# A four-layer graph network on one core: one gathered tile of each body of 56 is fetched row by row by SyncE and ScalarE

## What was changed

In layers 2 and 3 the last tile (RJ = 3) of group 6 (RC) of every body is no longer gathered by POOL. Its 128 rows are fetched by 128 DMAs of one row each: SP issues 96, in six portions of 16 between its window loads, and ACT issues 32, in four portions of 8 behind the windows 1 to 4. The row numbers come through a small load of a column of `src_cols` into one partition (`row_i`) and from there into registers, without a runtime check of their bounds. SP's index load for the second half of a body moves from the body's start to slot 5. PE waits for the 128 rows beside the group's three gathers. The very last tile of each layer is gathered with 42 rows instead of 128.

```diff
+ROWS, RC, RJ = (1, 2), 6, 3
+SP_ROWS, ACT_ROWS = 16, 8
+SP_SLOTS, ACT_SLOTS = range(0, 6), range(1, 5)
+ACT_FROM = SP_ROWS * len(SP_SLOTS)
+LAST = E - (NBR * TB - 1) * P
+        row_i = sb("row_i", [1, 2, P], i32)
+        def landed(l, c, i, last=0):
+            each = [TB - (k in ROWS and c == RC) for k in range(LAYERS)]
+            tiles = sum(each[:l]) * (FULL + (c < REST)) + each[l] * (i + (1 - last))
+            return 16 * tiles
+        def row_indices(eng, name, k, n, at):
+                eng.dma_start(row_i[0:1, k, at.start:at.stop], d["src_cols"][at.start:at.stop, bass.ds((n * BODY + RC) * TB + RJ, 1)].rearrange(
+                    "p a -> a p")).then_inc(row_idx[name], 16)
+        def fetch_rows(eng, k, l, at):
+            eng.sem_inc(s_junk["loads" if k == 0 else "act"], 1)
+            _, regs = nc.values_load_multi_w_load_instructions(
+                row_i[0:1, k, at.start:at.stop], engines=(eng.engine,), min_val=0, max_val=N - 1,
+                skip_runtime_bounds_check_because="a source is a node, as it is for the indirect gathers")
+            for r, reg in zip(at, regs):
+                eng.dma_start(ring[r:r + 1, RC, RJ, :], tables[l][bass.ds(reg, 1), :]).then_inc(rows_landed[l], 16)
...
                     for j in range(TB):
+                        if l in ROWS and (c, j) == (RC, RJ):
+                            continue
                         k = (c % PIECE) * TB + j
+                        n = LAST if isinstance(i, int) and (i, c, j) == (FULL, REST - 1, TB - 1) else P
                         g.indirect_dma_start(
-                            out=ring[:, c, j, :], out_offset=None, in_=tables[l][:, :],
-                            in_offset=bass.IndirectOffsetOnAxis(ap=idx[:, p, k:k + 1], axis=0)).then_inc(gathered[c], 16)
+                            out=ring[0:n, c, j, :], out_offset=None, in_=tables[l][:, :],
+                            in_offset=bass.IndirectOffsetOnAxis(ap=idx[0:n, p, k:k + 1], axis=0)).then_inc(gathered[c], 16)
...
+                def layer12(l, i, ks, following):
+                    for slot in range(SLOTS):
+                        if slot % 5 == 0 and not (isinstance(i, int) and i == 0):
+                            indices12(l, i, slot // 5)
+                        if FEW_ and slot < ks:
                             rows_in(l, i * SLOTS + slot, slot)
+                        if slot not in SP_SLOTS:
+                            continue
+                        if slot == SP_SLOTS[0]:
+                            eng.wait_ge(row_idx["sp"], 16 * ((l - ROWS[0]) * IT + i + 1))
+                            eng.wait_ge(mm[l], after(i * BODY + RC - BODY + 1))
+                        fetch_rows(eng, 0, l, range((slot - SP_SLOTS[0]) * SP_ROWS, (slot - SP_SLOTS[0] + 1) * SP_ROWS))
+                    if following:
+                        row_indices(eng, "sp", 0, i + 1, sp_rows)
...
+                def fetch(l, i, slots):
+                    for slot in slots:
+                        if slot == ACT_SLOTS[0]:
+                            when(row_idx["act"], 16 * ((l - ROWS[0]) * IT + i + 1), eng, "act")
+                            when(mm[l], after(i * BODY + RC - BODY + 1), eng, "act")
+                        at = ACT_FROM + (slot - ACT_SLOTS[0]) * ACT_ROWS
+                        fetch_rows(eng, 1, l, range(at, at + ACT_ROWS))
...
                             for slot in range(count):
                                 finish(l, i * SLOTS + slot, slot)
+                                if count == SLOTS and slot in ACT_SLOTS:
+                                    fetch(l, i + 1, (slot,))
+                                if count == SLOTS and slot == 0:
+                                    row_indices(eng, "act", 1, i + 1, act_rows)
...
-                            when(gathered[c], 16 * TB * uses(l, c, i), eng, "pe")
+                            when(gathered[c], landed(l, c, i), eng, "pe")
+                            if c == RC:
+                                when(rows_landed[l], 16 * P * (i + 1), eng, "pe")
```

More of the change, by code:

```diff
@@ L50 @@
 BASES = (7, 2, 3, 4)
+ROWS, RC, RJ = (1, 2), 6, 3
+SP_ROWS, ACT_ROWS = 16, 8
+SP_SLOTS, ACT_SLOTS = range(0, 6), range(1, 5)
+ACT_FROM = SP_ROWS * len(SP_SLOTS)
+assert ACT_FROM + ACT_ROWS * len(ACT_SLOTS) == P
+LAST = E - (NBR * TB - 1) * P
+assert 1 < LAST <= P
 UROWS = 2 * NCOL - -(-TILES * 3 * UC // 2)
@@ L251, in program @@
         gathered = [sem(f"gathered{b}") for b in range(BODY)]
+        row_idx = {n: sem("row_idx_" + n) for n in ("sp", "act")}
+        rows_landed = {l: sem(f"rows_landed{l}") for l in ROWS}
         ea_in = [sem(f"ea_in{k}") for k in range(2)]
@@ L305, in uses @@
             return l * (FULL + (c < REST)) + i + 1
+        def landed(l, c, i, last=0):
[3 more added lines that the diff above has]
+        def row_indices(eng, name, k, n, at):
+            with nc.allow_non_contiguous_dma(reason="a tile's indices to one partition"):
+                eng.dma_start(row_i[0:1, k, at.start:at.stop], d["src_cols"][at.start:at.stop, bass.ds((n * BODY + RC) * TB + RJ, 1)].rearrange(
[7 more added lines that the diff above has]
+                eng.dma_start(ring[r:r + 1, RC, RJ, :], tables[l][bass.ds(reg, 1), :]).then_inc(rows_landed[l], 16)
         def before(i, c, lag):
@@ L902, in layer3 @@
                     if has(i, c, 0):
-                        eng.wait_ge(gathered[c], 16 * TB * uses(3, c, i))
+                        eng.wait_ge(gathered[c], landed(3, c, i))
                         eng.wait_ge(pre, after(n + 1))
@@ L1009, in load_idx @@
                     for c in range(p * PIECE, (p + 1) * PIECE):
-                        eng.wait_ge(gathered[c], 16 * TB * (uses(l, c, i) - 1))
+                        eng.wait_ge(gathered[c], landed(l, c, i, 1))
                 load(idx[:, p, :], d["src_cols"][:, bass.ds((2 * i + p) * ST, ST)], idx_ready[p])
@@ L1107, in run @@
                 eng.wait_ge(p_stored, 16 * NC)
[L1109 to L1118, removed]
-                            rows_in(l, i * SLOTS + slot, slot)
@@ L1121, in run, with indices12 @@
-                for l in (1, 2):
-                    layer12(l, 0, 0)
-                    if l == 2:
+                def indices12(l, i, p):
+                    load_idx(l, i, p)
+                    if l == 2:
+                        if not (isinstance(i, int) and i == 0):
+                            eng.wait_ge(onehot[2], after((2 * i + p - 1) * PIECE))
+                        load(wr[:, p, :], d["weight_cols"][:, bass.ds((2 * i + p) * ST, ST)], wt_in[p])
+                sp_rows = range(0, ACT_FROM)
@@ L1124, in run @@
+                for l in (1, 2):
+                    row_indices(eng, "sp", 0, 0, sp_rows)
+                    if l == 1:
+                        eng.wait_ge(h_stored, 16 * 2 * NC)
+                    else:
+                        for p in range(2):
+                            indices12(2, 0, p)
                         eng.wait_ge(tables_ready, 1)
-                    if FEW_:
-                        for slot in range(SLOTS):
-                            rows_in(l, slot, slot)
+                    layer12(l, 0, SLOTS, True)
@@ L1128, in run @@
                     with eng.Fori(1, FULL) as i:
-                        layer12(l, i, SLOTS)
-                    layer12(l, FULL, FN_FEW - FULL * SLOTS)
+                        layer12(l, i, SLOTS, True)
+                    layer12(l, FULL, FN_FEW - FULL * SLOTS, False)
                     if not FEW_:
@@ L1306, in finish @@
                     put(b_table[at, :], fab[:, b, F:], m["out"])
+                act_rows = range(ACT_FROM, P)
+                def fetch(l, i, slots):
[5 more added lines that the diff above has]
+                        fetch_rows(eng, 1, l, range(at, at + ACT_ROWS))
                 for l in (1, 2):
+                    row_indices(eng, "act", 1, 0, act_rows)
+                    if l == 1:
+                        eng.wait_ge(h_stored, 16 * 2 * NC)
+                    fetch(l, 0, ACT_SLOTS)
                     if FEW_:
@@ L1317, in run @@
                     else:
+                        with eng.Fori(0, FULL) as i:
+                            row_indices(eng, "act", 1, i + 1, act_rows)
+                            fetch(l, i + 1, ACT_SLOTS)
                         all_windows(eng, lambda k, slot, base: finish(l, k, slot, base))
```

## The program it belongs to

```python
h = jnp.maximum(_layernorm(x, axis=-1), 0.0)
x = x + _L0_gnn_ref(h, edge_index, edge_attr_10, ...)   # layer 1: attention over edges
h = jnp.maximum(_layernorm(x, axis=-1), 0.0)
x = x + _L1_gnn_ref(h, W_neigh, W_self, b_self, src, dst)
#   agg = segment_sum(feat[src], dst); out = feat @ W_self + b + (agg / deg) @ W_neigh
h = jnp.maximum(_layernorm(x, axis=-1), 0.0)
x = x + _L2_gnn_ref(h, edge_index, edge_weight, W, b)
#   features = 0.95 * segment_sum(x[src] * w[:, None], dst); out = (x + features + 0.05 * x) @ W + b
h = jnp.maximum(_layernorm(x, axis=-1), 0.0)
x = x + _L3_gnn_ref(h, edge_attr_32, W1, b1, ...)       # layer 4: an MLP over edges
```

## The kernel as it stood

| what | value |
|---|---|
| median of 3 runs (lowest, highest) | 8327.11 us (8325.26, 8328.5) |
| profiled execution: its own time | 8325.92 us |
| its span in the profile | 8323.8 us |
| PE busy | 6117.9 us (73%) |
| POOL busy | 6146.1 us (74%) |
| DVE busy | 3869.4 us (46%) |
| ACT busy | 1759.6 us (21%) |

### Profiler output for the unedited kernel

The page is one execution under the profiler, slowest core; times in us unless marked ns, Lnnn a source line. Parts: engine busy times, 40 slices in busy tenths (PEclk is TensorE's granted clock), DMA queues, the critical chain, the costliest instruction groups (busy, mean ns, idle before and its releaser), DMA issues.

```text
span 8323.8 us, 172504 instructions
## 1 busy us (share of the span) xinstructions
PE 6117.9 (73%) x30516; PEld 5020.8 (60%) x30516; DVE 3869.4 (46%) x16230; ACT 1759.6 (21%) x5996; POOL 6146.1 (74%) x6457
## 2 busy tenths in 40 slices
PE   6777777777666666666656666666668999999999
PEld 4666666666555555555544444444447888888887
DVE  7777777777633333333333333333333444444444
ACT  5333333333200000000001110111002222222222
POOL 6777777777377777777767777777776777777776
PEclk7555555555555555555555555555555555555555
DMA  4222222222222222222222222222222232322322
GB/s 116 68 68 68 68 68 68 67 68 67 80 63 64 63 64 63 63 64 63 63 61 70 70 70 70 70 70 70 70 70 72 79 80 79 79 79 79 80 79 70
DMA packets 547599, 592.31 MB, mean 71 GB/s; under 512 B 251539, under 2 KB 428681, under 8 KB 546922
## 3 DMA queue, kind: packets, MB, share of 16 engines
q0 software_dynamic: 206336, 422.99, 19.5%
q1 hardware_dynamic: 243626, 117.11, 5.8%
q10 hardware_dynamic: 96960, 46.41, 2.2%
HBM read 524.46 MB, written 61.32 MB: 70 GB/s over the span
## 4 chain that ended last, share of the span: by engine, by line
POOL 38%; PE 28%; issue 19%; DVE 7%; DMA 3%; DVEq 2%; ACT 1%; SPq 1%; POOLq 1%; ACTq 0%
POOL ring L957 38%; PE bank L1362 28%; DMA ring<-h_table,idx 2%; DVEq L292 1%; DVE U L522 1%; SPq L970 1%; DVE U L521 1%; DMA U<-u_table 0%; DVE U L547 0%; POOLq L274 0%; DVE U L545 0%; DVEq L349 0%; ACT U L1226 0%; DVE U L640 0%; ACT R L1173 0%
## 5 line engine op out<-in xcount | busy, mean ns | idle before, releaser
L957 POOL DMA_INDIRECT ring<-h_table,idx x4836 | 4611.1, 953 | 1633.8 <-issue 1593.5
L1362 PE MATMUL bank<-S,ring 128*128 128x32 f32 x12920 | 3081.8, 403 | 540.3 <-DMA ring<-h_table,idx 414.9
L1362 PEld LDWEIGHTS bank<-S,ring 128*128 128x128 f32 x12920 | 2875.8, 328 | 869.5 <-issue 809.5
L957 POOL DMA_INDIRECT ring<-a_table,idx x1612 | 1533.9, 952 | 514.3 <-issue 509.4
L1282 ACT ACTIVATE U<-U,eps_c 64x1 f32<-64x1 f32 x606 | 178.4, 294 | 3580.3 <-DVE U L787 3559.0
L1362 PE MATMUL bank<-S,CD 64*128 64x128 f32 x3224 | 835.1, 438 | 10.6 <-DMA S<-b_table 10.0
L1362 PE MATMUL bank<-S,ones 128*1 128x32 f32 x3224 | 235.8, 237 | 735.3 <-DMA ring<-h_table,idx 638.0
L1362 PEld LDWEIGHTS bank<-S,CD 64*128 64x128 f32 x3224 | 717.2, 325 | 90.1 <-issue 77.4
L1226 ACT ACTIVATE U<-U 128x139 f32<-128x139 f32 x1624 | 496.2, 307 | 831.1 <-DVE U L522 819.4
L1362 PEld LDWEIGHTS bank<-S,ones 128*1 128x1 f32 x3224 | 174.0, 101 | 778.3 <-issue 778.1
L483 DVE TENSOR_TENSOR S<-iota,dloc 128x128 f32<-128x128 f32 (+1 forms) x1615 | 469.5, 291 | 349.3 <-issue 334.0
(11 more groups left out here) (216 smaller groups left out, 6584.6 us busy)
## 6 DMA issues: line engine op xcount, KB each, us to landing
ring<-h_table,idx POOLq DMA_INDIRECT x4836
CD<-in_ea_rows SPq DMA_DIRECT2D x403, 64.0 KB
ring<-a_table,idx POOLq DMA_INDIRECT x1612
U<-u_table SPq DMA_DIRECT2D x1218, 8.7 KB
xh_table<-U ACTq DMA_DIRECT2D x202, 64.0 KB
U<-xh_table SPq DMA_DIRECT2D x202, 64.0 KB
U<-in_ea_cols SPq DMA_DIRECT2D x58, 154.0 KB
ea_rows<-in_ea_cols SPq DMA_DIRECT2D x58, 154.0 KB
```

The source lines that it names most:

```text
L957: g.indirect_dma_start(out=ring[:, c, j, :], out_offset=None, in_=tables[l][:, :], in_offset=bass.IndirectOffsetOnAxis(ap=idx[:, p, k:k + ...
L1362: return nc.tensor.matmul(to, l_, r_, start=start, stop=stop)
```

## Forecast, written ahead of the run

The prediction took GpSimd's gather issue to bound layers 2 and 3 and TensorE the last layer. Saving 58 gathers of 1.25 us, 72 us, with the added SP and ACT work off the path, gave 8,255 us, range 8,242 to 8,370.

## Timing with the edit

The edit cost 2.9% of the run time.

| kernel | median, us | lowest to highest | runs |
|---|---|---|---|
| before | 8327.77 | 8325.26 to 8328.5 | 4 |
| with the change | 8569.48 | 8564.88 to 8570.97 | 4 |

The ratio is 1.0289 (95% interval 1.0276 to 1.0302), 242 us more. The span in the profile went from 8323.8 to 8567.3 us, by 243.5.

A forecast was written before the change was run, and what follows sets the result against it.

The forecast's parts named there:

- GpSimd sets the pace of layers 2 and 3: GpSimd's gather issue bounds layers 2 and 3 at 1.25 us each; 58 fewer gathers save 72 us, all on the path.
- SP needs some 50 us of 68 a body: SP's 96 rows per body take 34 to 43 us; with window loads and index waits some 50 of 68 us, off the path.
- the sum: SP's cost per row: one DMA plus two or three register operations of 37 ns, together 0.35 to 0.45 us.
- ACT's 8 rows per window: ACT's 8 row fetches behind a window take about 3 us and fall in its idle time.
- A late start makes PE wait once: In each layer a late start of the rows makes TensorE wait at group 6 once; the ring absorbs it.
- The strongest way to the other side: One 0.27 us load per register makes SP the pace, 290 us more, about 8,600 us; chance of slower by over 0.2%: 0.19.

## Afterwards

### Why the prediction was wrong

The main cause of the 242 us is where ScalarE's row DMAs stand in layer 3. A window there is finished by a round of PE, DVE, ACT and PE, and ACT's program is in order. The portion of 8 rows, 0.56 us of register load and 3.1 us of DMA issue, was put between the last store of one window and the square root of the next, so everything behind it in ScalarE's program came about 3.9 us later (4.1 us from the stores to the square root, where it was 0.2). PE's start-to-start time for the two groups of a window was 8.7 us without a portion and 12.2 to 12.5 behind one. In a body three windows took 8.7, 8.6 and 9.5 us (medians), three 12.5, 12.3 and 12.2, and the last, over the loop's end, 14.6; in all 78.5 us, where GpSimd's pace had allowed 70.2. The 2.4 us that the last is longer than its neighbours were not isolated; PE waits there up to 2.9 us for DVE's one-hot matrix, and it did so about once a body before the change too (48.4 us in 18 waits in 1,200 us, and 43.0 us in 16 after). With ScalarE's rows left out the kernel took 8296.97 us and a body of layer 3 68.9; with SyncE's 96 left out instead, 8513.36 us and 78.3; with ScalarE's rows all kept but issued in layer 3 in the middle of a window, where ScalarE waits for products anyway, 8308.98 us and 69.0. These three ran on a chip on which the kernel before took 8340.61 us.

Point by point:

- *GpSimd sets the pace of layers 2 and 3, 1.25 us a gather, 58 gathers less are 72 us.* Right before the change, and right in size wherever GpSimd stayed the pace: an even body of layer 2 fell from 70.0 to 68.7 us. In layer 3 it did not stay the pace. With ScalarE's portions moved and SyncE's first 96 rows left out, the kernel took 67.7 us less than the one before (8272.94 against 8340.61), near the forecast 72.
- *SP needs some 50 us of 68 a body, the rows are in time.* Right for the even bodies, but mis-sized. Sixteen rows take 6.4 to 6.9 us plus 0.98 us of register load, 0.46 to 0.49 us a row where the sum had 0.35 to 0.45; a first body with its 7 window loads took SP 57 us. PE waited for the new rows in the first three bodies of layer 2 (36.5, 9.7 and 5.4 us) and in the first of layer 3 (18.4 us), and in no later one. In the even bodies of layer 2 SP was not the pace either: they lasted 68.7 us, GpSimd's 55 gathers at 1.25 us.
- *ACT's 8 rows per window (about 3 us) fall in idle time.* This is the step that failed. The size was near (3.1 us, and 0.56 for the load). But the idle time of ScalarE, in layer 3 6.3 to 8.6 us of a window's 10 before the square root, with two store issues of 0.5 us in it, was taken as free wherever it lay. It lies in waits for DVE and PE inside the round; work put behind it delays the next window. In layer 2, whose windows end with the normalisation and two stores, without ScalarE's copy and the products, the same portions cost nothing: its even bodies were 68.7 us with them and 68.8 without. That the shorter round is the reason was not tested by itself.
- *A late start makes PE wait once, and the ring absorbs it.* Missed, by 36 us. PE waited in three bodies of layer 2 and not in one, and the ring holds rows and not indices: the next index load stood behind SP's 96 rows, and GpSimd waited 24.6 and 16 us for indices in the first two bodies of layer 2. Without those rows in the first body alone the kernel took 36.0 us less (8272.94 against 8308.98).
- *The strongest way to the other side: each register needs its own load, SP becomes the pace, about 8,600 us.* The time came out near that (8569.48 us), but not by that way. One load filled 16 registers in 0.98 us, 0.06 us a register. The time that agreed was chance: the body of layer 3 was 8.4 us longer, that of layer 2 1.3 shorter, where the rival wanted 5 us on both.

The 10 us per body that GpSimd waited for indices in layer 3 looked like the cause in the list of waits and was back-pressure: SP begins its rows when PE has read group 6 of the body before, PE was late, and so were the rows and the index load behind them. With ScalarE's rows gone it fell from 160.8 us in 1,200 to 0.9; with SyncE's rows gone as much waiting (158.9 us) was for a place in the ring.

The Trainium skill says in "DMA: Bandwidth & Descriptors", section "Anatomy of one DMA — SWDGE (gpsimd) path", that a semaphore wait of a DMA happens on the sequencer that issues it, before dispatch. The traces here agree for SP: its own sequencer stood in the semaphore waits ahead of an index load (line 1046 of the changed kernel) for up to 19.1 us. On both queues what came behind a block of row DMAs left after it: on ACT the next window's square root, 4.1 us after the stores, and on SP the index load, behind 57 us of rows and window loads.

### What to carry to other kernels

Before work is given to an engine that is "20% busy", write down the round it takes part in and ask on which side of its waits the work lands: here the same four portions of 8 DMAs cost 8.4 us a body behind a window's last store and next to nothing between the copy and the wait for the products (bodies of 69.0 us, and 68.9 without them). Small work that another engine is waiting for (an index load) must not stand behind a long block that only has to be done some time later, and the first round of a loop needs its own look, since the helper may start late. When two new waits appear together, take each suspect's load away by itself: here the wait that stayed the same led to the cause, and the one that changed its name was back-pressure.

### What the runs showed of the hardware

- A load of registers from on-chip memory has a large fixed part and a small one per register: on SP 0.27 us for one register in the kernel before (line 292) and 0.98 us for 16 in the changed one, which is (0.98 - 0.27) / 15 = 0.05 us for each further one; on ACT 0.56 us for 8. The Trainium skill, "DMA: Bandwidth & Descriptors", section "Latency and other measured facts", names a floor of about 600 ns for `tensor_load`; the shortest in the trace of the kernel before took 264 ns, so the measurement decides here.
- A DMA of one row of 512 B, its address in a register, took 0.225 us of SP's sequencer and 0.213 us of ACT's, and one started 0.41 to 0.44 us after the other on SP (6.38 and 6.80 us for 16, with 15 steps between them) and 0.40 to 0.42 us on ACT (3.04 and 3.16 us for 8).
- 7,424 such DMAs beside the gathers did not slow the gathers' issue: its median was 944 ns before and after. The 947 ns of the three later traces do not follow the number of row DMAs, as one of them had 1,856.
